# After the GRU: three layer norms without a mean, by centred state, weights and bias

## What was changed

The turning back is now a matmul of the state with a centring matrix (identity minus 1/128), to which the two centred attention vectors are joined as two more columns: one product per tile gives the centred state in node order and the attention terms. wpre, w3 and the bias lose the mean of each row on VectorE in earlier steps, so that the rows ahead of the last three norms have mean zero. These norms need a sum of squares only: on VectorE by a multiply that also sums, on ScalarE by Square with a sum (for X's first state half and Y's second attention half). Shifts fall away. The state's norm goes wholly to GpSimd, as one operation for each half; X's attention norm and Y's second go to ScalarE. One group of four filler matmuls goes, and the order of VectorE's list changes. The core of the diff:

```diff
-        centre = sb("centre", [P, P])
+
+        centre_wa = sb("centre_wa", [P, P + 2])
+        centre, wa_c = centre_wa[:, 0:P], centre_wa[:, P:P + 2]
         wa = sb("wa", [P, 2])
-        wa_c = sb("wa_c", [P, 2])
+        wpre_c, w3_c, bias3_c = sb("wpre_c", [P, C]), sb("w3_c", [P, C]), sb("bias3_c", [P, C])
+        row_stats, row_means = sb("row_stats", [P, 3, 6]), sb("row_means", [P, 3, 2])
...
+        def back_part(s, h):
+
+            return back_banks[s][h][:, 0:HT * (P + 2)].rearrange("p (t w) -> p t w", w=P + 2)
...
-                pe.wait_ge(var_ready["gru"][s], 2)
+                pe.wait_ge(var_ready["gru"][s], 1)
...
-                        last = nc.tensor.transpose(back_banks[s][h][:, cols(t)], hT[s][:, cols(t)], ident[:])
+                        last = nc.tensor.matmul(back_part(s, h)[:, t % HT, :], hT[s][:, cols(t)], centre_wa[:],
+                                                start=True, stop=True)
                     last.then_inc(back_done[s], 1)
...
-            def last_times_wa(s):
+            def att_bcast(s):
+
+                pe.wait_ge(ecol_ready[s], 1)
                 if s == X:
 
                     pe.wait_ge(r_ready, STEPS)
-                times_wa(wa_bank[s], s).then_inc(last_wa_done[s], 1)
-
-            def att_bcast(s):
-
-                pe.wait_ge(ecol_ready[s], 1)
-                if s == Y:
+                else:
 
                     pe.wait_ge(umax_ready[X], NT)
                 for t in range(NT):
@@ -487,26 +491,26 @@
             def att_lin_start(s, h):
 
                 pe.wait_ge(x2_ready[s], h + 1)
-                if s == Y and h == 0:
-
-                    pe.wait_ge(ecol_ready[Y], 1)
                 if s == Y and h == 1:
 
                     pe.wait_ge(umax_ready[Y], NT)
                 residual(lin_banks["att"][s][h], x2[s], h)
 
             def att_lin(s):
+                if s == X:
+                    pe.wait_ge(weights_centred, 2)
...
                 for h in HALVES:
-                    linear("att", s, h, wpre, False)
+                    linear("att", s, h, wpre_c, False)
...
-            step(STEPS - 1, after_h=[lambda: post_back(X)], last=[lambda: last_times_wa(X)])
-            keep_warm(4, X)
+            step(STEPS - 1, after_hn=[lambda: post_back(X)])
             att_bcast(X)
             keep_warm(4, X)
             post_back(Y)
-            last_times_wa(Y)
             att_lin_start(X, 0)
...
+            def state_squares(s, h):
+
+                act.wait_ge(res_ready, HT)
+                for t in half(h):
+                    last = nc.scalar.activation(xo[s][:, t, :], y[s][:, t, :], ACT.Square, accum_out=ssq[s][:, t:t + 1])
+                last.then_inc(state_squared, 1)
+
+            def att_squares(s, h):
+                act.wait_ge(lin_done["att"][s], h + 1)
+                for t in half(h):
+                    last = nc.scalar.activation(xo[s][:, t, :], lin_banks["att"][s][h][:, cols(t)], ACT.Square,
+                                                accum_out=ssq[s][:, t:t + 1])
+                last.then_inc(att_squared, 1)
+
+            def att_norm(s, h):
+
+                act.wait_ge(agg_done["att"][s], 2)
+                act.wait_ge(rstd_ready["att"][s], h + 1)
+                for t in half(h):
+                    last = nc.scalar.activation(xs[s][:, t, :], lin_banks["att"][s][h][:, cols(t)], ACT.Copy,
+                                                scale=rstd[s][:, t:t + 1])
+                last.then_inc(xs3_ready[s][h], 1)
+
             def l3_norm(s, h):
 
-                act.wait_ge(shift_ready[s], h + 1)
-                for t in half(h):
-                    last = nc.scalar.activation(xo[s][:, t, :], y[s][:, t, :], ACT.Identity,
-                                                bias=shift[s][:, t:t + 1], scale=rstd[s][:, t:t + 1])
+                act.wait_ge(rstd_ready["l3"][s], h + 1)
+                for t in half(h):
+                    last = nc.scalar.activation(xo[s][:, t, :], y[s][:, t, :], ACT.Copy, scale=rstd[s][:, t:t + 1])
                 last.then_inc(out_ready[s], 1)
...
+            step(STEPS - 1, after_hb=[lambda: state_squares(X, 0)])
...
             att_softmax(X, 0)
             att_softmax(X, 1)
-            norm_state(Y, 0)
-            norm_state(Y, 1)
             att_softmax(Y, 0)
             att_softmax(Y, 1)
+            att_norm(X, 0)
+            att_norm(X, 1)
             agg_copy("att", Y, 0)
             agg_copy("att", Y, 1)
+            att_squares(Y, 1)
+            att_norm(Y, 1)
             agg_copy("l3", X, 0)
...
+            def square_sum(s, t):
+
+                return tick(nc.vector.tensor_tensor_reduce(
+                    out=picked[:, t, :], in0=y[s][:, t, :], in1=y[s][:, t, :], scale=1.0, scalar=0.0,
+                    op0=ALU.mult, op1=ALU.add, accum_out=ssq[s][:, t:t + 1]))
+
+            def centred(k, src, dst, done):
+                dve.wait_ge(post_loaded, 16 * 6)
+                m = tick(nc.vector.bn_stats(row_stats[:, k, :], src[:]))
+                dve.wait_ge(dve_done, m)
+                m = tick(nc.vector.bn_aggr(row_means[:, k, :], row_stats[:, k, :]))
+                dve.wait_ge(dve_done, m)
+                nc.vector.tensor_scalar(dst[:], src[:], row_means[:, k, 0:1], None, ALU.subtract).then_inc(done, 1)
...
+            def scale_rows(kind, s, h, src, dst):
+
+                dve.wait_ge(rstd_ready[kind][s], h + 1)
+                for t in half(h):
+                    last = nc.vector.tensor_scalar(dst[s][:, t, :], src(t), rstd[s][:, t:t + 1], None, ALU.mult)
...
-                marks = [tick(nc.vector.scalar_tensor_tensor(
-                    y[s][:, t, :], back_banks[s][h][:, cols(t)], half_mask[:, s, t:t + 1], x1[s][:, t, :],
-                    ALU.mult, ALU.add)) for t in half(h)]
-                moments_of(s, h, in_y(s), marks)
-                variance("gru", s, h)
+                marks = []
+                for t in half(h):
+                    r = nc.vector.scalar_tensor_tensor(y[s][:, t, :], back_part(s, h)[:, t % HT, 0:P],
+                                                       half_mask[:, s, t:t + 1], x1[s][:, t, :], ALU.mult, ALU.add)
+                    if s == X and h == 0:
+                        r.then_inc(res_ready, 1)
+                    else:
+                        marks.append(tick(r))
+                return marks
+
+            def state_squares(s, marks):
+                for t, mark in zip(range(NT - len(marks), NT), marks):
+                    dve.wait_ge(dve_done, mark)
+                    last = square_sum(s, t)
+                return last
+
+            def state_variance(s, last):
+
+                dve.wait_ge(dve_done, last)
+                if s == X:
+                    dve.wait_ge(state_squared, 1)
+                nc.vector.tensor_scalar(ve[s][:], ssq[s][:], 1.0 / C, LN_EPS, ALU.mult, ALU.add)\
+                    .then_inc(var_ready["gru"][s], 1)
+
+            def post(s):
+                last = state_squares(s, post_res(s, 0) + post_res(s, 1))
+                if s == X:
+                    state_times_wa(X)
+                state_variance(s, last)
 
             terms_mark = [0, 0]
 
             def state_times_wa(s):
 
-                dve.wait_ge(last_wa_done[s], 1)
-                hwa = wa_bank[s][:, 0:2 * NT].rearrange("p (t e) -> p e t", e=2)
-                terms_mark[s] = tick(nc.vector.tensor_tensor(
-                    ecol[s][:], hwa, half_mask[:, s, :].unsqueeze(1).to_broadcast([P, 2, NT]), ALU.mult))
+                for h in HALVES:
+                    ts = slice(h * HT, (h + 1) * HT)
+                    dve.wait_ge(back_done[s], h + 1)
+                    hwa = back_part(s, h).rearrange("p t w -> p w t")[:, P:P + 2, :]
+                    terms_mark[s] = tick(nc.vector.tensor_tensor(
+                        ecol[s][:, :, ts], hwa, half_mask[:, s, ts].unsqueeze(1).to_broadcast([P, 2, HT]), ALU.mult))
 
             def sum_times_wa(s):
 
@@ -949,15 +1013,9 @@
             def attention_terms(s):
 
                 dve.wait_ge(dve_done, terms_mark[s])
-                dve.wait_ge(rstd_ready["gru"][s], 2)
+                dve.wait_ge(rstd_ready["gru"][s], 1)
                 nc.vector.tensor_tensor(ecol[s][:], ecol[s][:], rstd[s][:].unsqueeze(1).to_broadcast([P, 2, NT]),
                                         ALU.mult).then_inc(ecol_ready[s], 1)
-
-            def state_shifts(s, h):
-                ts = slice(h * HT, (h + 1) * HT)
-                dve.wait_ge(rstd_ready["gru"][s], h + 1)
-                nc.vector.scalar_tensor_tensor(state_shift[:, ts], moments[s][:, ts, 0], -1.0, rstd[s][:, ts],
-                                               ALU.mult, ALU.mult).then_inc(state_shift_ready, 1)
...
+            def att_variance(s, h):
+
+                ts = slice(h * HT, (h + 1) * HT)
+                dve.wait_ge(att_squared, 1)
+                nc.vector.scalar_tensor_tensor(ve[s][:, ts], ssq[s][:, ts], C * LN_EPS, deg3_c[s][:, ts],
```

(143 more changed lines are left out.)

21 lines of the change are left out of this document (8 added, 13 removed).

## The computation

```python
def _layernorm(x, axis=-1, eps=1e-05):
    m = jnp.mean(x, axis=axis, keepdims=True)
    v = jnp.var(x, axis=axis, keepdims=True)
    return (x - m) / jnp.sqrt(v + eps)
...
# L2, attention over the graph
    h = jnp.einsum('bnf,fu->bnu', x, W_pre)
    e_s = jnp.einsum('bnu,u->bn', h, a_snd)
    e_r = jnp.einsum('bnu,u->bn', h, a_rec)
    logits = e_s[:, :, None] + e_r[:, None, :]
    logits = jax.nn.leaky_relu(logits, negative_slope=0.2)
    logits = jnp.where(mask, logits, neg_inf)
    att = jax.nn.softmax(logits, axis=1)
    out = jnp.einsum('bsr,bru->bsu', att, h)
...
# L3
    degree = jnp.sum(adj, axis=-1)
    d_inv = jnp.power(degree + 1e-06, -0.5)
    adj_norm = d_inv[:, :, None] * adj * d_inv[:, None, :]
    z = jnp.einsum('bnm,bmf->bnf', adj_norm, x)
    z = jnp.einsum('bnf,fo->bno', z, weight) + bias
...
x = _layernorm(x + _L0_gnn_ref(x, adj, L0_gnn_kernel), axis=-1)
x = _layernorm(x + _L1_gnn_ref(x, adj, nodemask, ...), axis=-1)   # 4 GRU layers
x = _layernorm(x + _L2_gnn_ref(x, adj, L2_gnn_W_pre, L2_gnn_a_snd, L2_gnn_a_rec), axis=-1)
x = _layernorm(x + _L3_gnn_ref(x, adj, L3_gnn_weight, L3_gnn_bias), axis=-1)
```

## Where the time went without the edit

| what | value |
|---|---|
| time, median of 2 runs | 125.74 us (125.59 to 125.89) |
| profiled execution, its own time | 126.54 us |
| its span, slowest core (6) | 124.8 us (all cores 122.3 to 124.8) |
| busy: PE, DVE, ACT, POOL | 111.9, 90.3, 69.6, 54.8 us |
| stretch 84 to 96 us: PE, DVE, ACT, POOL busy | 11.71, 10.97, 5.87, 5.68 us |
| stretch 96 to 108 us | 9.86, 9.56, 10.04, 5.17 us |
| stretch 108 to 116 us | 8.00, 6.86, 1.53, 2.09 us |
| stretch 116 to 124.8 us | 3.09, 5.51, 3.40, 2.78 us |

### One profiled run, no edit

How to read it: one execution, slowest core, us unless ns; L and a number is a source line. 1 busy time by engine, 2 the same in 40 slices (tenths; PEclk the granted TensorE clock), 3 DMA queues, 4 the chain that set the end, 5 groups by cost and what they waited for, 6 DMA issues and landing times.

```text
span 124.8 us, 1812 instructions; the slowest of 8 cores (122.3 to 124.8 us)
## 1 busy us (share of the span) xinstructions
PE 111.9 (90%) x556; PEld 89.6 (72%) x556; DVE 90.3 (72%) x276; ACT 69.6 (56%) x141; POOL 54.8 (44%) x76
## 2 busy tenths in 40 slices
PE   5938989999999999999999999999998689999910
PEld 4518978488857878788888888888866478798810
DVE  0126599636993697999968748487999879698871
ACT  4426956652576457566476545654429979412271
POOL 3032286996246467065938120400592622622250
PEclk9999999999999999999999999999999999999995
DMA  2999897000000000000000000000000000000013
GB/s 95 120 242 317 217 298 241 17 0 3 0 0 0 0 5 0 0 0 0 0 3 5 0 0 0 0 0 0 0 3 5 0 0 0 0 0 0 0 50 120
DMA packets 4041, 5.43 MB, mean 44 GB/s; under 512 B 960, under 2 KB 2368, under 8 KB 4032
## 3 DMA queue, kind: packets, MB, share of 16 engines
q1 hardware_dynamic: 4032, 5.33, 15.8%
HBM read 4.80 MB, written 0.52 MB: 43 GB/s over the span
## 4 chain that ended last, share of the span: by engine, by line
PE 68%; DVE 13%; DMA 6%; issue 5%; POOL 3%; SPq 1%; POOLq 1%; ACT 0%; DVEq 0%
DMA a_raw_x<-in_adj 6%; PE b_u L385 6%; PE b_u L377 4%; PE b_u L376 4%; PE b_u L375 4%; PE b_t L369 3%; PE b_r L376 3%; PE b_r L377 3%; PE b_r L375 3%; PE b_z L375 3%; PE b_z L377 3%; PE b_z L376 3%; DVE att_x L966 2%; PE b_agg L271 2%; PE b_r L308 2%
## 5 line engine op out<-in xcount | busy, mean ns | idle before, releaser
L1190 POOL TENSOR_TENSOR rstd_x<-ve_x,exps 128x2 f32<-128x2 f32 x8 | 5.9, 742 | 14.6 <-DVE ve_x L761 8.7
L638 ACT ACTIVATE uT_hi<-b_u 128x512 fp32r<-128x512 f32 x8 | 4.8, 598 | 10.5 <-PE b_u L377 7.8
L1236 POOL TENSOR_TENSOR hT_lo_y<-hT_y,hT_hi_y 128x512 fp32r<-128x512 f32 x4 | 5.2, 1310 | 12.2 <-ACT hT_hi_y L606 8.8
L653 ACT ACTIVATE rg<-b_r,half_b 128x512 f32<-128x512 f32 x8 | 5.5, 689 | 7.7 <-PE b_r L377 7.7
L1190 POOL TENSOR_TENSOR rstd_y<-ve_y,exps 128x2 f32<-128x2 f32 x8 | 5.6, 702 | 9.2 <-DVE ve_y L761 3.2
L658 ACT ACTIVATE zg<-b_z,half_b 128x512 f32<-128x512 f32 x8 | 5.5, 688 | 5.8 <-PE b_z L377 5.8
L894 DVE SCALAR_TENSOR_TENSOR rg<-rg,hb 128x512 f32<-128x512 f32 x8 | 5.5, 692 | 3.0 <-ACT rg L653 3.0
L1228 POOL TENSOR_TENSOR wh_lo<-whht,wh_hi 128x384 fp32r<-128x384 f32 x4 | 4.2, 1054 | 7.2 <-ACT wh_hi L586 7.2
L785 DVE CUSTOM_DVE_ANT_0 picked<-a_raw_x,ident 128x128 f32<-128x128 f32 x4 | 1.2, 293 | 8.3 <-DMA a_raw_x<-in_adj 8.3
L1236 POOL TENSOR_TENSOR hT_lo_x<-hT_x,hT_hi_x 128x512 fp32r<-128x512 f32 x4 | 5.1, 1284 | 4.5 <-ACT hT_hi_x L606 4.5
L447 PE MATMUL b_lin<-ones,ident 128*128 128x256 f32 x16 | 5.6, 486 | 1.4 <-POOL exps L1147 1.4
(11 more groups left out here) (341 smaller groups left out, 380.4 us busy)
## 6 DMA issues: line engine op xcount, KB each, us to landing
a_raw_x<-in_adj SPq DMA_DIRECT2D x4, 256.0 KB, 6.2
a_raw_y<-in_adj SPq DMA_DIRECT2D x4, 256.0 KB, 8.1
wiht<-in_wiht SPq DMA_DIRECT2D x1, 576.0 KB, 9.5
whht<-in_whht SPq DMA_DIRECT2D x1, 576.0 KB, 9.8
x_x<-in_x SPq DMA_DIRECT2D x1, 256.0 KB, 8.4
x_y<-in_x SPq DMA_DIRECT2D x1, 256.0 KB, 9.1
w1t<-in_w1t SPq DMA_DIRECT2D x1, 256.0 KB, 9.0
out<-xo_x SPq DMA_DIRECT2D x2, 128.0 KB, 1.7
```

The costliest lines, as they stand in the source:

```text
L653: nc.scalar.activation(rg[:], b_r[:], ACT.Tanh, bias=half_b[:, layer, 0:1], scale=0.25)\
L1190: nc.gpsimd.tensor_tensor(rstd[s][:, ts], ve[s][:, ts], exps[:, NT:NT + HT], ALU.pow)\
L1236: nc.gpsimd.tensor_tensor(hT_lo[s][:], hT[s][:], hT_hi[s][:].bitcast(F32), ALU.subtract)\
```

## On the chip

Change in run time: +4.0%.

The kernel got slower: 131.05 us median of 12 runs against 126.38 us median of 10 runs of the kernel before, a ratio of 1.040 with a 95% interval of 1.036 to 1.044. The forecast was 125.4 us, 124.1 to 126.7.

The account below looks back on a forecast made before the run. Ahead of the attention VectorE was taken to set the order, with TensorE busy from 107.25 to the tail. 125.7 plus 0.8 (X's delay) minus 0.9 (tail) gave 125.6, shaded to 125.4 us, range 124.1 to 126.7.

Parts of the forecast that it names:

- Y's state 0.7 us late: Last GRU step: full matmul ahead of the r gate (0.45 us more) and X's first maximum delay Y's state about 0.7 us.
- X's fourth maximum at 98.0: Attention, VectorE: X's fourth maximum, at 96.45 before, stands behind Y's residual, squares and terms and starts at 98.0.
- X's projection 1.3 us late: Attention: X's late reciprocals delay its aggregate's copy; its projection, at 103.93 before, starts near 105.2, 1.3 us late.
- 0.5 us absorbed by TensorE's old wait: TensorE's 0.50 us wait at 107.25 for Y's weights absorbs about 0.5 of X's delay; 0.8 us stays.
- The tail gives back 0.9 us: Tail, VectorE: blocks near 1.05 us, from 1.34, save 0.65 us of queue and 0.25 in the last block.
- The strongest way to end slower: X's late maximum and reciprocals cost 1.3 us, Y's aggregate copy 0.8, tail returns 0.9: 126.9; over 2% slower 0.05.

## Looking back

### Why the prediction was wrong

The forecast was no clear change, 125.4 us; the kernel got 4.0% slower (interval 3.6 to 4.4%). The main cause is the new order of VectorE's list through the attention, with that of GpSimd's beside it, not the arithmetic: with the old order of VectorE's list and of the powers and weights in GpSimd's, and all of the new arithmetic, the ratio was 1.0097, and every core needed 40.0 to 40.1 us from X's last state to the end, where the changed kernel needs 42.3 at full clock and up to 44.0 with the lower one, and the kernel before 40.4. VectorE's list and GpSimd's were put back together, so their shares are not known one by one. A second, smaller cause lies at the start of the GRU (1.4 us from the first product with X's adjacency to X's first new state). With both undone the ratio was 0.9957 (interval 0.9926 to 0.9988).

| part, us on a core | before | after | old order and small operations moved |
|---|---|---|---|
| first product with X's adjacency to X's first state | 14.35 to 14.62 | 15.75 to 16.08 | 14.30 to 14.63 |
| first to second splitting by ScalarE (first GRU step) | 13.43 to 13.70 | 14.51 to 14.55 | 13.36 to 13.68 |
| X's last state to the start of Y's | 7.81 | 9.04 to 9.10 | 8.03 to 8.07 |
| X's last state to X's attention projection | 19.55 | 22.4, or 23.8 to 24.2 at the lower clock | 19.62 to 19.68 |
| X's last state to the end | 40.3 to 40.5 | 42.2 to 42.3, or 43.6 to 44.0 at the lower clock | 40.0 to 40.1 |

Point by point:

- **Y's state 0.7 us late: mis-sized.** It came 1.27 us late on the core compared, one that kept the full clock in both kernels. The old order gave back 1.0 of it with the full product for turning back left in place; 0.26 us are left for that product and the rest. The forecast had charged 0.45 us for the product, and TensorE did take that much longer for it (0.81 us in place of 0.36), but left only about 0.25 for the work on X put in front of Y's update. In the changed kernel's last step VectorE also took 0.92 us for an operation of 0.68 (rg) and 0.57 us for one of 0.18 (ecol_x) while GpSimd normalised X. With the old order rg still took 0.92 us and ecol_x 0.15; no run took this overlap away, so its cause is not shown.
- **X's fourth maximum at 98.0: nearly right.** It started at 98.31.
- **X's projection 1.3 us late: this is the step that failed.** The forecast had X's aggregate and projection late by what VectorE's own list adds; the projection was 2.9 us late at full clock. It followed VectorE's list alone and let Y's first maximum start when its terms were ready. It left out that the terms go through TensorE, where their broadcast stood behind X's aggregate (as before the change), and that this waited for weights whose reciprocals VectorE now made only after all of Y's residual and squares, and which GpSimd made only after a power for Y of 1.01 us. VectorE stood still for 2.15 us, with the next reciprocals of X behind the wait. With the broadcast alone moved ahead of the aggregate that wait was 0.39 us, and the cores at full clock needed 40.5 to 40.8 us to the end in place of 42.3.
- **TensorE's clock: not foreseen.** TensorE's idle time ahead of X's aggregate grew from 1.38 to 2.23 us (no matmul ran in it). Behind it four of eight cores fell from 2.4 to 1.2 GHz; on one of them the granted clock was 1.00 over 3 us and 0.52 over the next 3, and a pair of 256-column matmuls took 1.06 us in place of 0.59. With fillers in the gap no core fell, and the ratio was 1.0275 in place of 1.040. A core that fell lost 1.3 to 1.7 us, and the slowest core sets the time. The Trainium skill, "TensorE: Matmul & The Clock Gate", Part 1, tells of a gate with these two rates, which activity releases and lack of it closes; by that rule, the trace and the filler run agree. In the timed executions of the changed kernel only each core's mean clock is known. In 11 of the 13, the profiled one included, some core had 0.970 to 0.981, where the kernel before had no core under 0.984 in the recorded executions that the ratio counts. That fits falls in most of them, but does not place them: with the old order too some core often had 0.978 to 0.981, and in the one such core that was traced the low stretch lay at 90.3 to 93.7 us, around the end of the GRU, and cost nothing (40.1 us to the end).
- **0.5 us absorbed by TensorE's old wait: right in kind, too large.** The projection was 2.92 us late, the second half of Y's aggregate 2.65, the last product 2.55. The 0.50 us that the forecast read was idle time of the weight load; the matmuls themselves were held up by 0.27 us there (107.25 came 0.70 us after the pair before, where 0.43 is the usual distance), and 0.27 was absorbed.
- **The tail gives back 0.9 us: right in kind, a little large.** The blocks with squares took 1.08 us in place of 1.34, as forecast (1.05), and 0.65 us came back. The term that was too large is the queue: the last block still began 0.38 us after its product was there, in place of 0.64, because the two products of Y come 0.64 us apart and a block takes 1.08. This gain in the tail is the one place found where the new arithmetic is faster, and it shows once the order is repaired.
- **The first GRU step: not looked at.** The forecast left out the small operations that the change puts into early steps. Four of 0.15 us ahead of VectorE's four splits of X's adjacency made GpSimd's select take 2.66 us in place of 0.57; behind the select stand GpSimd's weights and splits, for which TensorE now waited 0.47 and 0.55 us where it had not waited before, and ScalarE's first splitting, which came 0.3 to 0.6 us later. From the first product with X's adjacency to X's first new state it took 1.4 us more. With these four moved behind step 4 the select took 0.57 us and all of the 1.4 us came back.

On a core that fell to the lower clock the parts add up to about 1.4 (start of the GRU) plus 1.9 (order at full clock) plus 1.5 (lower clock) = 4.8 us, where the ratio stands for 5.0 with an interval of about 0.5 to either side. The other runs add up alike: with fillers in the gap 3.3 against 3.5 by the ratio, with the four small operations moved 3.4 against 3.3, with the old order alone 1.0 against 1.2, and with Y's broadcast moved 2.9 against 2.2, where the interval reaches from 1.4 to 3.0.

The strongest way to end slower was put at 126.9 us. It named the right delay (late maximum and reciprocals of X), but not the wait between the lists, the clock or the first step, and was about 4 us short.

### What to carry to other kernels

Follow an engine's reordered list through the lists of the engines that it hands work to and gets work from: a piece that is ready waits behind whatever stands in front of it in the next list, and here moving a single line of TensorE's list was worth 1.8 us. Where TensorE's idle time grows, price the clock behind it as well, and on many cores price it for the slowest one. An operation added off the critical chain can still move a neighbour into a collision, so the early stages are to be compared too, and a change of arithmetic is best timed with the old order first.

### What the runs showed of the hardware

- GpSimd's select over 128x256 elements took 0.57 us when VectorE's four 128x512 subtractions (both inputs in SBUF) began 0.27 us after GpSimd's preceding power, and 2.66 us when they began 0.56 us after it. In both cases the subtractions had begun before the select, by 0.39 us in the fast case and by 0.10 in the slow one. In the slow case the select ended behind all four, at 22.84 against 22.56, and each of the four took 0.68 us; in the fast case the second of them took 0.89 in place of 0.68. So either side can be the one that is held up, and a few tenths of a microsecond in the start decide which. The Trainium skill, "SBUF — State Buffer", section "Who interferes with whom", says that a VectorE instruction with two inputs in SBUF contends with GpSimd's reads of SBUF and that issue order decides who blocks. That the two hold each other up agrees with these rows; that the first to start wins does not sort them, as VectorE's row was first both times, and the wait lasted over all four of its instructions. That a shared port is the reason was not tried by itself; shown is that the start of VectorE's splits decides it.
- TensorE's clock does not fall on every core behind the same idle time: four of eight cores fell with the changed order (idle for 2.2 us), five of eight with that order and the four small scalings moved (2.2 us), three of eight with the broadcast moved (2.3 us), and they were other cores in each of these runs.
